# Cross attention: the second copy of the query halves made by DMA transfers instead of by ScalarE, VectorE and GpSimd

## What was changed

ScalarE writes each `q_hh` half once, VectorE each `q_ll` half once, GpSimd's `double_q` is gone. For each unit the sync engine's queue (SP) starts four transfers inside SBUF, of 64 partitions x 512 float32 each, that write the other 64 partitions; `score` waits for those of its own head.

```diff
@@ sync
+            def twin_q(unit, b):
+                for h in range(2):
+                    rows, other = slice(64 * h, 64 * h + 64), slice(64 - 64 * h, P - 64 * h)
+                    sp.wait_ge(mh_ok, halves(unit, "q") + h + 1)
+                    sp.dma_start(q_hh[other, b, h].bitcast(F32), q_hh[rows, b, h].bitcast(F32)).then_inc(qh_twin[h], 16)
+                    if h == 0:
+                        sp.wait_ge(half_out, lows(unit))
+                    else:
+                        sp.wait_ge(misc_out, place(unit, "q") + 1)
+                    sp.dma_start(q_ll[other, b, h].bitcast(F32), q_ll[rows, b, h].bitcast(F32)).then_inc(ql_twin[h], 16)
+
+            twin_q(0, 0)
             with sp.Fori(0, PAIRS - 2) as p:
+                twin_q(p * 2 + 1, 1)
                 sp.wait_ge(wx_used, p + 1)
                 sp.wait_ge(wx_in, p * 16 + 32)
                 load_pair(p + 2)
+                twin_q(p * 2 + 2, 0)
+            for unit in range(UNITS_X - 3, UNITS_X):
+                twin_q(unit, unit % 2)
@@ gpsimd: double_q and its two calls taken out
-                pool.tensor_copy(q_ll[0:64, b, 1], q_ll[64:P, b, 1].bitcast(F32)).then_inc(q_low, 1)
...
-                pool.tensor_copy(q_ll[64:P, b, 0], q_ll[0:64, b, 0].bitcast(F32)).then_inc(q_ok, 1)
@@ scalar: high_q
-                    for rows in (slice(64 * h, 64 * h + 64), slice(64 - 64 * h, P - 64 * h)):
-                        act.activation(q_hh[rows, b, h], banks[64 * h:64 * h + 64, MISC], ACT.Copy, scale=SCALE_X)\
-                            .then_inc(mh_ok, 1)
+                    rows = slice(64 * h, 64 * h + 64)
+                    act.activation(q_hh[rows, b, h], banks[rows, MISC], ACT.Copy, scale=SCALE_X).then_inc(mh_ok, 1)
@@ vector: low_q
-                    dve.wait_ge(mh_ok, halves(unit, "q") + 2 * h + 2)
-                    if doubled:
-                        dve.scalar_tensor_tensor(q_ll[other, b, h], banks[rows, MISC], SCALE_X,
-                                                 q_hh[rows, b, h].bitcast(F32), ALU.mult, ALU.subtract)
+                    dve.wait_ge(mh_ok, halves(unit, "q") + h + 1)
@@ tensor: score
                     pe.wait_ge(misc_out, place(unit, "q") + 1)
-                    pe.wait_ge(q_ok, unit + 1)
+                    pe.wait_ge(qh_twin[h], unit * 16 + 16)
+                    pe.wait_ge(ql_twin[h], unit * 16 + 16)
```

More of the change, by code:

```diff
@@ L227, in mk_decoder @@
         mh_ok = sem("mh_ok")
-        qlo_ok = sem("qlo_ok")
-        q_low = sem("q_low")
-        q_ok = sem("q_ok")
+        qh_twin = [sem("qh_twin0"), sem("qh_twin1")]
+        ql_twin = [sem("ql_twin0"), sem("ql_twin1")]
         v_ok = sem("v_ok")
@@ L353, in halves, with lows @@
                 before_ = FIRST_JOBS[:FIRST_JOBS.index((unit, name))]
-                return sum({"k": 2, "q": 4, "v": 0}[n[0]] for _, n in before_)
-            return unit * 8 + {"k0": 0, "k1": 2, "q": 4}[name]
+                return sum({"k": 2, "q": 2, "v": 0}[n[0]] for _, n in before_)
+            return unit * 6 + {"k0": 0, "k1": 2, "q": 4}[name]
+        def lows(unit):
+            if isinstance(unit, int) and unit == 0:
+                return sum(n[0] in "kq" for _, n in FIRST_JOBS[:FIRST_JOBS.index((0, "q")) + 1])
+            return unit * 3 + 3
         block = ctx.enter_context(nc.Block())
@@ L508, in split_wo @@
                 pool.sem_inc(wx_used, 1)
-            def double_q(unit, b):
-                pool.wait_ge(qlo_ok, unit)
-                pool.sem_inc(pool_go, 1)
-                pool.tensor_copy(q_ll[0:64, b, 1], q_ll[64:P, b, 1].bitcast(F32)).then_inc(q_low, 1)
-                pool.wait_ge(q_low, unit)
-                pool.sem_inc(pool_go, 1)
-                pool.tensor_copy(q_ll[64:P, b, 0], q_ll[0:64, b, 0].bitcast(F32)).then_inc(q_ok, 1)
-                pool.wait_ge(q_ok, unit + 1)
             def split_v(unit, b, a, base):
@@ L549, in _ @@
                     unit, nu = p * 2 + b, p * 2 + b + 1
-                    double_q(nu, 1 - b)
                     if b == 0:
@@ L565, in _ @@
             unit = UNITS_X - 2
-            double_q(unit + 1, 1)
             add_o(unit * 2, 0, unit)
@@ L1119, in low_x21, with low_q @@
                                   ALU.subtract).then_inc(nTl2_ok, 1)
-            def low_q(unit, b, heads_=(0, 1), doubled=False):
+            def low_q(unit, b, heads_=(0, 1)):
                 for h in heads_:
-                    rows, other = slice(64 * h, 64 * h + 64), slice(64 - 64 * h, P - 64 * h)
-                    dve.wait_ge(mh_ok, halves(unit, "q") + 2 * h + 2)
-                    if doubled:
-                        dve.scalar_tensor_tensor(q_ll[other, b, h], banks[rows, MISC], SCALE_X,
-                                                 q_hh[rows, b, h].bitcast(F32), ALU.mult, ALU.subtract)
+                    rows = slice(64 * h, 64 * h + 64)
+                    dve.wait_ge(mh_ok, halves(unit, "q") + h + 1)
                     dve.scalar_tensor_tensor(q_ll[rows, b, h], banks[rows, MISC], SCALE_X, q_hh[rows, b, h].bitcast(F32),
                                              ALU.mult, ALU.subtract).then_inc(misc_out if h else half_out, 1)
-                if 1 in heads_:
-                    dve.wait_ge(misc_out, place(unit, "q") + 1)
-                    dve.sem_inc(q_ok if doubled else qlo_ok, 1)
             def low_k(unit, b, c, heads_=(0, 1), bank=MISC):
@@ L1175, in _ @@
             low_k(0, 0, 1, bank=O_BANK)
-            low_q(0, 0, doubled=True)
+            low_q(0, 0)
             for t in range(TILES, NT):
```

## The program it belongs to

```python
qh = (q @ Wq).reshape(B, N, NUM_HEADS, HEAD_DIM).transpose(0, 2, 1, 3)
kh = (kv @ Wk).reshape(B, M, NUM_HEADS, HEAD_DIM).transpose(0, 2, 1, 3)
vh = (kv @ Wv).reshape(B, M, NUM_HEADS, HEAD_DIM).transpose(0, 2, 1, 3)
scores = jnp.einsum('bhnd,bhmd->bhnm', qh, kh) * scale
attn = jax.nn.softmax(scores, axis=-1)
out = jnp.einsum('bhnm,bhmd->bhnd', attn, vh)
return out.transpose(0, 2, 1, 3).reshape(B, N, INNER) @ Wo + bo
```

## Baseline

| what | value |
|---|---|
| median of 3 runs | 1001.07 us (998.13 to 1001.66) |
| profiled execution: time, span | 998.14 us, 996.3 us |
| PE busy | 923.7 us (93%) |
| DVE busy | 690.2 us (69%) |
| ACT busy | 616.2 us (62%) |
| POOL busy | 344.7 us (35%) |
| chain that ended last | PE 64%; DVE 15%; issue 11%; ACT 8%; POOL 1% |

### Profiler output for the unedited kernel

How to read it: one execution, slowest core, us unless ns; L and a number is a source line. 1 busy time by engine, 2 the same in 40 slices (tenths; PEclk the granted TensorE clock), 3 DMA queues, 4 the chain that set the end, 5 groups by cost and what they waited for, 6 DMA issues and landing times.

```text
span 996.3 us, 16470 instructions
## 1 busy us (share of the span) xinstructions
PE 923.7 (93%) x4996; PEld 737.0 (74%) x4996; DVE 690.2 (69%) x1023; ACT 616.2 (62%) x1156; POOL 344.7 (35%) x423
## 2 busy tenths in 40 slices
PE   3499895899999999999999999888899999999997
PEld 3378784787878877788787777686677777777775
DVE  6457676788888888888888887457655555555554
ACT  2476673899889899898988998644222222222222
POOL 4244341242424323333333222362334344333340
PEclk9699997999999999999999999899999999999999
DMA  4000000000000000000000000200111111111111
GB/s 149 0 2 1 0 0 0 16 18 0 16 1 0 16 0 16 0 16 0 0 0 0 0 0 1 66 4 29 48 33 46 47 47 47 45 34 47 47 32 43
DMA packets 10778, 21.62 MB, mean 22 GB/s; under 512 B 2465, under 2 KB 5153, under 8 KB 10530
## 3 DMA queue, kind: packets, MB, share of 16 engines
q1 hardware_dynamic: 10754, 21.32, 7.1%
HBM read 20.27 MB, written 1.05 MB: 21 GB/s over the span
## 4 chain that ended last, share of the span: by engine, by line
PE 64%; DVE 15%; issue 11%; ACT 8%; POOL 1%; DVEq 0%; ACTq 0%; POOLq 0%
PE banks L1742 8%; PE banks L1740 8%; PE banks L1741 8%; PE banks L1504 6%; DVE nmax L1144 4%; PE banks L1515 3%; DVE pT_l L1150 3%; PE banks L1700 3%; PE banks L1516 3%; PE banks L1701 3%; PE banks L1702 3%; PE banks L1397 3%; PE banks L1494 3%; PE banks L1495 3%; DVE k_st L1139 2%
## 5 line engine op out<-in xcount | busy, mean ns | idle before, releaser
L1150 DVE TENSOR_TENSOR pT_l<-banks,pT_h 128x512 fp32r<-128x512 f32 x256 | 168.1, 686 | 60.1 <-ACT pT_h L764 55.8
L1144 DVE TENSOR_REDUCE nmax<-banks 128x1 f32<-128x1024 f32 x128 | 156.7, 1224 | 9.4 <-PE banks L1495 3.4
L1504 PEld LDWEIGHTS banks<-ident,probs 128*128 128x128 f32 x1024 | 121.3, 140 | 46.4 <-DVE pT_l L1150 22.1
L1504 PE MATMUL banks<-ident,probs 128*128 128x128 f32 x1024 | 149.9, 274 | 5.1 <-DVE pT_l L1150 2.6
L764 ACT ACTIVATE pT_h<-banks 128x512 fp32r<-128x512 f32 x256 | 144.6, 596 | 9.3 <-PE banks L1504 4.9
L758 ACT ACTIVATE probs<-banks,nmax 128x1024 f32<-128x1024 f32 x128 | 142.7, 1114 | 6.3 <-DVE nmax L1144 5.2
L1515 PE MATMUL banks<-pT_h,v_hl 128*128 128x512 f32 x256 | 120.5, 471 | 3.5 <-DVE pT_l L1150 3.3
L1740 PE MATMUL banks<-nT_h,wf_h 128*128 128x512 f32 x272 | 118.8, 437 | 1.6 <-DVE hid L1272 1.6
L887 ACT ACTIVATE hid_h<-hid 128x512 fp32r<-128x512 f32 x68 | 43.0, 632 | 123.6 <-DVE hid L1275 111.9
L534 POOL TENSOR_TENSOR o_all<-o_all,o_low 64x512 f32 (+1 forms) x32 | 41.2, 1288 | 205.8 <-ACT o_low L771 205.8
L1742 PE MATMUL banks<-nT_h,wf_l 128*128 128x512 f32 x272 | 107.5, 395 | 0.0
(11 more groups left out here) (238 smaller groups left out, 1972.5 us busy)
## 6 DMA issues: line engine op xcount, KB each, us to landing
wf_raw<-wf_dram SPq DMA_DIRECT2D x34, 384.0 KB, 3.0
wraw<-wx_dram SPq DMA_DIRECT2D x8, 384.0 KB, 3.1
x_sb<-x_dram SPq DMA_DIRECT2D x2, 512.0 KB, 4.1
ctxT<-ctxT_dram SPq DMA_DIRECT2D x1, 1024.0 KB, 6.9
out_dram<-y_out SPq DMA_DIRECT2D x4, 256.0 KB, 2.5
sel<-sel_dram SPq DMA_DIRECT2D x1, 768.0 KB, 6.2
wqkv<-wqkv_dram SPq DMA_DIRECT2D x1, 384.0 KB, 5.7
wp<-wp_dram SPq DMA_DIRECT2D x1, 256.0 KB, 6.0
```

Source lines behind the costliest of these rows:

```text
L1144: dve.tensor_reduce(nmax[:, h * QB + q:h * QB + q + 1], banks[:, S_BANK + 2 * (q % 2):S_BANK + 2 * (q % 2) + 2] .rearrange("p a n -> p (a ...
L1150: dve.tensor_tensor(pT_l[:, kb % 4], banks[:, PT_BANK + kb % 2], pT_h[:, kb % 4].bitcast(F32), ALU.subtract).then_inc(pTl_ok, 1)
L1504: mm = pe.transpose(banks[:, PT_BANK + kb % 2, q * P:(q + 1) * P], probs[:, h, q, kb * P:(kb + 1) * P], ident[:])
```

## Measured

Change in run time: -1.0%.

The changed kernel takes 990.12 us in the median (987.03 to 992.30), the kernel before 1000.54 us (998.13 to 1001.66) beside it: a ratio of 0.9897, 95% interval 0.9863 to 0.9931, so 10.4 us less, with 7 to 14 us inside the interval. The profiled execution took 992.3 us with a span of 990.5 us.

A forecast was written before the change was run, and what follows sets the result against it. The prediction took TensorE to bound the cross attention; about 0.42 us saved per unit, 15 times, gave 6.3 us, with unit 0 near zero, so 1001.1 - 6.3 = 994.8 us, range 990.5 to 1000.5.

The forecast's parts named there:

- TensorE bounds the stage, and relief pays only where it stands still: Cross attention: TensorE busy 98.8 of 100 us, ScalarE 89.6, VectorE 84.0; relieving others pays only where TensorE waits for them.
- The first stop: Beside each unit's query, between TensorE's last score matmul and next transposes: 0.29 us lost, predicted to close.
- The second stop: One block later, costing 0.23 us; predicted to shrink to about 0.1 us, as VectorE still makes a 0.67 us low half.
- Only one of a unit's two copies counts: ScalarE's query copies ahead of `high_p`: the change takes one copy of 0.60 us from that chain.
- Fifteen units: Cross attention: the query is made 15 times in this way, at about 0.42 us per unit, so 6.3 us.
- Unit 0 comes out near zero: Unit 0, without slack: some 2.5 us of ScalarE and VectorE work goes, a landing of about 2.5 us comes.
- The strongest way to the other side: Four transfers in one queue land over 5 us late; first scores wait about 1 us, 15 times: about 1010 us.

## Looking back

### Why the direction was right and the size too small

The main cause is ScalarE's second copy of the query's high half, one per head and unit, because of where it stood. With that copy alone moved to DMA the kernel took 985.16 us where the kernel before took 996.40 us (ratio 0.9907, the whole change has 0.9897); with the whole change but that copy put back on ScalarE it took 998.77 us, and no gain was left. With no DMA at all, and the second copies still on ScalarE but both behind the sixth `high_p`, instead of ahead of the third and the fifth, a unit took 27.86 us as with the transfers, against 28.5 us before. So neither the DMA nor GpSimd made the loop faster: `high_p`, the ScalarE step that feeds VectorE's `pT_l` and through it TensorE's next transposes, came earlier.

Point by point:

- *TensorE bounds the stage, and relief pays only where it stands still.* Right. A unit got 0.62 us shorter, and 0.59 us of that lies at the two stops beside the query.
- *The first stop closes, worth 0.29 us.* Right in its mechanism, a little small: from the unit's start to the matmul behind the transposes 5.79 us became 5.48, a gain of 0.31 us. Four transposes that had stopped took 0.41 us to the next matmul, four that had not 0.35 us, and the stop's own length leaves that out.
- *The second stop, one block later, only shrinks, from 0.23 to 0.1 us, because VectorE still makes a low half between the two `pT_l`.* This is the step that failed. The stop closed, and with the slower transposes behind it was worth 0.28 us instead of 0.13, which is 2.1 us over fourteen units. The low half stood between the two `pT_l` before as well: the second starts 1.21 us after the first in both kernels (304.31 to 305.52, 300.60 to 301.81), so it came earlier by as much as the first. Even by the forecast's own numbers, with `high_p` 0.60 us earlier and TensorE 0.29 us, the stop had to shrink by 0.31 us, which is more than its 0.23. Two sizes were off too. The shift was taken as one duration, 0.60 us, but `high_p` came 0.74 us earlier: 1.22 us lay between the start of the first of two copies and `high_p`, 0.48 us between a single copy and `high_p`. And a rest of about 0.1 us comes out only if VectorE's steps are added up by their lengths of 0.67 us and more, while one follows the other by 0.60 us (from 301.21 to 301.81). Both are distances between starts, which a timeline shows and a duration doesn't. The Trainium skill, "ScalarE: Activation LUTs", section "What ACT_TABLE_LOAD costs", says that ACTIVATEs one behind the other overlap by about 93 ns. The traces agree for a single copy and `high_p` (0.58 us long, the next 0.48 us later, in 14 of 15 units), and not for the two copies of one query half, which took 1.20 us together, nor for the second of them and `high_p` (0.61 us from start to start in all 15).
- *Only one of a unit's two copies counts.* Right, by the traces; the runs moved both heads' copies together. The first head's stood ahead of the `high_p` of these two stops. The other stood ahead of an exponential, which began 6.36 us after the unit's start before and 5.18 us after; of the unit's 0.62 us only 0.03 are left for it.
- *Fifteen units.* One too many. The unit from 186.31 us on took 27.89 us before and after. Its ScalarE had no output of a previous head to copy first: its query copy began 1.80 us after the unit's start, against 2.78 us later in the loop, so there was no stop to close. Fourteen stretches at 0.61 to 0.62 us are 8.6 us, not 6.3.
- *Unit 0 comes out near zero.* Nearly: from ScalarE's first copy to the first score 4.25 us passed before and 3.72 us after, 0.5 us less. The two transfers' landing took about the place of the two VectorE steps; with VectorE still writing both low halves, and only the high half's copy taken from ScalarE, it was 3.59 us. From the start of unit 0's query product to that first copy another 1.2 us went (2.87 to 1.67 us), and that is the clock's: the product's matmuls started 0.43 us apart before (granted clock of 164.6 to 166.2 us 0.50, the 1.2 GHz level) and 0.23 us apart after (1.00, the 2.4 GHz level), in work that runs ahead of the first changed instruction, after stops of 2.34 and 1.55 us. Whether the change has a part in that clock isn't shown.
- *The strongest way to the other side: transfers that land over 5 us after their sources.* It didn't come. They landed in 2.2 to 2.7 us, and in the loop TensorE never waited for one. The Trainium skill, "SBUF — State Buffer", section "The DMA setup-cost knee", fits a transfer by about 2 us plus its bytes at 436 GB/s, which gives an estimate of 2.3 us for 128 KB; the trace agrees.

What the traces place as the change's is 8.6 + 0.5 = 9.1 us. The measured 10.4 us has an interval of 7 to 14, so the rest can't be told from the differences outside the loop: between the two profiled executions they are the 1.2 us of unit 0's query product and, the other way, 4 us behind the loop, where the granted clock of 660 to 700 us was 1.00 before and 0.91 after. At nearly the same mean clock, 0.978 and 0.979, one execution of each kernel took 998.14 and 987.03 us.

### What to carry to other kernels

On an engine that works in order, a step is priced by what stands behind it: a copy of 0.6 us ahead of a step that TensorE waits for cost 0.6 us a unit, and at a place where ScalarE waits anyway it cost nothing, so moving it there gave the loop as much as a transfer did. Work such shifts out with the distances between starts, on both sides of the step, and ask of each later stop by how much both the step it waits for and the waiting engine move. Count how many times the stop occurs in the trace, not how many times the loop runs. An operation that another engine does in time (here GpSimd's 0.61 us copies) can stay where it is.

### What the runs showed of the hardware

In this kernel a matmul group that had stopped for another engine lost more than its wait: four transposes behind a stop held TensorE for 0.41 us, four without one for 0.35 us. Two ScalarE copies of one PSUM half to two partition halves didn't overlap (1.20 us together), and neither did the second of them and the read behind it (0.61 us from start to start); behind a single copy the same read began 0.1 us before the copy's end. What decides that wasn't tested.
